# Loads at the head of a queue's turn, and two exchanged blocks on VectorE, in an attention kernel with a sparse feed-forward

## The diff under test

SyncE issues the loads of the context of group `t+3` and of the rows of group `t+5` as the first thing of turn `t`, ahead of the wait for the maxima and of the stacks; before, they stood behind the stacks. On VectorE, from turn 0 on, the split of the queries and the statistics of the rows of group `t+4` change places: the statistics run behind the first pair of row maxima, the split behind the third. In the turns before 0 that order is kept.

```diff
             for t in range(FIRST, LAST + 1):
+                if 2 <= t + 3 < GROUPS:
+                    load_ctx(t + 3)
+                if 3 <= t + 5 < GROUPS:
+                    load_x(t + 5)
                 if there(t + 1):
 
                     wait(sp, act_mT, 2 * t)
                     wait(sp, pe_col, 8 * (t - 1))
                     stack(t + 1, k_scratch, k_out, k_moved, True)
                     stack(t + 1, q_scratch, q_out, q_moved, False)
-                if 3 <= t + 5 < GROUPS:
-                    load_x(t + 5)
-                if 2 <= t + 3 < GROUPS:
-                    load_ctx(t + 3)
                 if there(t + 2):
                     write_parts(t + 2, k_parts, k_scratch, k_out, k_moved, gp_split)
                     write_parts(t + 2, q_parts, q_scratch, q_out, q_moved, dve_split)
...
+            def first_stats(g):
+                if there(g):
+                    wait(dve, x_in[g % 4], 16 * (g // 4 + 1))
+                    stats(g, st1, ag1, dve_st1, dve_ag1, gp_rs1, 4 * g)
+
...
                 if there(t):
                     row_max(t, 0)
                     row_max(t, 1)
-                if there(t + 2) and t >= FIRST:
-                    split_queries(t + 2)
+                if t < 0:
+                    if there(t + 2) and t >= FIRST:
+                        split_queries(t + 2)
+                else:
+                    first_stats(t + 4)
                 if there(t):
                     row_max(t, 2)
                     row_max(t, 3)
...
                 if there(t):
                     row_max(t, 4)
                     row_max(t, 5)
-                if there(t + 4):
-                    wait(dve, x_in[(t + 4) % 4], 16 * ((t + 4) // 4 + 1))
-                    stats(t + 4, st1, ag1, dve_st1, dve_ag1, gp_rs1, 4 * (t + 4))
+                if t < 0:
+                    first_stats(t + 4)
+                elif there(t + 2):
+                    split_queries(t + 2)
```

## The computation

```python
x = x + _L0_xattn_ref(_layernorm(x), ctx_1024, ctx_1024, Wq, bq, Wk, bk, Wv, bv, Wo, bo)
x = x + _L0_ffn_ref(_layernorm(x), weight, bias, ...)
# attention
q = (Q @ Wq.T + bq)   # 16 heads
k = (K @ Wk.T + bk)
v = (V @ Wv.T + bv)
attn = softmax(q @ k.T / sqrt(8))
out = (attn @ v) @ Wo.T + bo
# feed-forward: two gates, from grouped convolution, batch norm over all tokens, gelu, linear
score = softmax(gelu(batch_norm(conv(x))) @ lin_w.T + lin_b)
s_v, s_i = top_k(score, 32)
out_branch = (x @ weight) * (score where it is among the 32 largest, else 0)
in_branch = (x * (score_in where it is among the 32 largest, else 0)) @ weight
return out_branch + in_branch + bias
```

## The kernel as it stood

| what | value |
|---|---|
| time, median of 2 runs | 598.29 us (594.72 and 601.86) |
| profiled execution: its time, its span | 590.92 us, 589.0 us |
| busy over the span: DVE / PE / ACT / POOL | 468.1 / 415.0 / 375.9 / 281.5 us |
| DMA | 52.79 MB, mean 90 GB/s |
| first stack read of a turn on SyncE, nine in a row | 113.36, 130.69, 147.71, 164.43, 182.66, 200.69, 218.78, 235.48, 251.66 us |
| window 60 to 340 us: SyncE's stack issues in the chain that ended last | 39.1% |
| the same: transfers of the context in that chain | 14.5% |

### Profiler output for the unedited kernel

One profiled execution on the slowest core, in us unless ns is written; L12 is line 12 of the kernel. 1 busy time (PEld: TensorE's weight loads), 2 busy tenths in 40 slices (PEclk: granted clock), 3 DMA queues, 4 the chain that ended last, 5 costly groups with the idle time before them and its releaser, 6 DMA issues.

```text
span 589.0 us, 15570 instructions
## 1 busy us (share of the span) xinstructions
PE 415.0 (70%) x5186; PEld 321.1 (55%) x5186; DVE 468.1 (79%) x2221; ACT 375.9 (64%) x1060; POOL 281.5 (48%) x346
## 2 busy tenths in 40 slices
PE   3444789888888989898998376776666666666432
PEld 1223677666766767776885155555555555555321
DVE  7626685778885868977775099999999999999990
ACT  2412565767765758776765696776666666666652
POOL 7442344544543544543211105666666666666665
PEclk9996797999997989999999555555555555555555
DMA  5776766678767668767700000000000000000000
GB/s 133 139 185 161 166 136 151 175 178 199 159 153 170 156 172 197 173 135 165 164 13 3 0 1 2 18 31 21 21 19 20 18 20 18 18 20 19 18 19 18
DMA packets 138680, 52.79 MB, mean 90 GB/s; under 512 B 105114, under 2 KB 130907, under 8 KB 137051
## 3 DMA queue, kind: packets, MB, share of 16 engines
q1 hardware_dynamic: 136424, 51.27, 36.1%
q10 hardware_dynamic: 2176, 0.52, 0.5%
HBM read 34.47 MB, written 16.78 MB: 87 GB/s over the span
## 4 chain that ended last, share of the span: by engine, by line
DVE 42%; SPq 21%; PE 14%; DMA 11%; issue 6%; ACT 3%; POOL 2%; POOLq 0%; ACTq 0%; DVEq 0%
DVE kst L854 21%; SPq L268 20%; DVE top_next L845 12%; DMA cT<-in_ctxT_dram 8%; DVE top_first L845 4%; PE ps_proj L373 3%; PE ps_pv L324 2%; PE ps_col L309 2%; DMA qst<-mT 2%; DMA k_scratch<-k_parts 1%; PE ps_row L353 1%; PE ps_proj L379 1%; SPq L219 1%; ACT x2n L545 1%; DVE m L732 1%
## 5 line engine op out<-in xcount | busy, mean ns | idle before, releaser
L732 DVE TENSOR_REDUCE m<-ps_row 128x8 f32<-128x512 f32 x128 | 82.1, 684 | 25.4 <-PE ps_row L353 24.9
L854 DVE MATCH_REPLACE8 kst<-top_next,kst 128x128 f32<-128x128 f32 x384 | 101.6, 290 | 0.0
L540 ACT ACTIVATE pT<-ps_col 128x512 f32<-128x512 f32 x128 | 68.7, 590 | 33.8 <-PE ps_col L309 33.8
L845 DVE MAX8 top_next<-kst 128x8 f32<-128x128 f32 x384 | 78.6, 290 | 0.0
L324 PE MATMUL ps_pv<-vx,pT 128*64 128x18 f32 x2048 | 75.7, 216 | 0.0
L324 PEld LDWEIGHTS ps_pv<-vx,pT 128*64 128x64 f32 x2048 | 69.3, 145 | 6.7 <-issue 3.8
L867 POOL TENSOR_SCALAR ve<-ag 128x4 f32<-128x4 f32 x32 | 7.2, 226 | 132.2 <-DVE ag L724 131.5
L514 PE MATMUL ps_proj<-wf_sb,x2T 128*128 128x128 f32 x128 | 33.2, 441 | 45.8 <-ACT x2T L676 45.8
L514 PEld LDWEIGHTS ps_proj<-wf_sb,x2T 128*128 128x128 f32 x128 | 28.5, 327 | 52.2 <-ACT x2T L676 52.2
L545 ACT ACTIVATE x2n<-xr,nm,rs 128x128 f32<-128x128 f32 x128 | 52.6, 495 | 2.5 <-POOL nm L874 2.5
L309 PEld LDWEIGHTS ps_col<-qst,kst 100*128 100x128 bf16 x1024 | 35.0, 100 | 20.1 <-issue 12.1
(11 more groups left out here) (99 smaller groups left out, 1090.7 us busy)
## 6 DMA issues: line engine op xcount, KB each, us to landing
k_scratch<-k_parts SPq DMA_DIRECT2D x32, 192.0 KB, 3.7
q_scratch<-q_parts SPq DMA_DIRECT2D x32, 192.0 KB, 3.8
kst<-k_scratch SPq DMA_DIRECT2D x32, 192.0 KB
qst<-q_scratch SPq DMA_DIRECT2D x32, 192.0 KB
xr<-in_x_dram SPq DMA_DIRECT2D x16, 256.0 KB, 4.2
cT<-in_ctxT_dram SPq DMA_DIRECT2D x16, 256.0 KB, 4.1
kst<-k_scratch SPq DMA_DIRECT2D x32, 128.0 KB
qst<-q_scratch SPq DMA_DIRECT2D x32, 128.0 KB
```

The costliest lines, as they stand in the source:

```text
L540: act.activation(pT[:, b % PT_RING, :, :], ps_col[b % 2][:, :, :], ACT.Exp, scale=SCALE).then_inc(act_exp, 1)
L732: dve.tensor_reduce(m32[:, b // 4, :, 4 * j:4 * j + 4].rearrange("q a h -> q h a"), ps_row[b % 2][:, :, :, :], AX.X, ALU.max).then_inc(dve ...
L845: ins = dve.max(top[:, n, :], src)
L854: ins = dve.match_replace(picked[s][:, p, cols], top[:, n, :], src, PICKED)
```

## Expected

The prediction took a loop through SyncE's queue and the context's landing as the bound, with the key parts' landing close behind. 13 turns at 1.06 + 0.3 to 0.5 us, some 18 us off 598.3, gave 581 us, range 571 to 595.

## On the chip

The kernel now needs 5.2% less time.

| | before | after |
|---|---|---|
| median | 598.22 us (10 runs, 592.33 to 607.45) | 566.34 us (11 runs, 559.01 to 571.98) |
| ratio | | 0.948, 95% interval 0.9433 to 0.9527 |
| span of the profiled execution | 589.0 us | 564.7 us |

The change is faster by 5.2%, more than the 2.9% forecast and outside the range of 571 to 595 us.

What follows compares the result with a forecast made beforehand.

Steps and rivals of the forecast that it cites:

- The loop: Attention phase, SyncE's queue: each turn pays stacks, context landing (3.88 us), key projection (1.14 us) and maxima copy in series; 16.0 us.
- The next bound: SyncE's wait for key parts to land in scratch, 26.6 us in 13 turns, comes next once the context's landing leaves.
- the saving per turn: Attention turns: 1.06 us from the wait for the maxima's copy plus 0.3 to 0.5 us, over 13 turns.
- a shorter landing: Key parts land in scratch sooner without 0.5 MB of loads ahead in SyncE's queue; estimated half a microsecond.
- the sum: 13 attention turns at 1.06 + 0.3 to 0.5 us, some 18 us off 598.3, gives 581 us.
- The exchange: VectorE: adds no work, removes a short wait for queries, but query parts are written later; neutral within some tenths.
- The other side: Loads ahead delay the stacks' landing past the next score matmuls: 1 us in 13 turns, 611 us; slower, chance 0.09.

## Review

### Why the prediction was too cautious

The main cause of the outcome: before the change every turn of the attention phase ran through one loop, the maxima's copy, twelve stack reads issued by SyncE, the context's load behind them, its landing (about 4 us), the key projection, the turning of the maxima, and again their copy. Moving both loads to the head of SyncE's turn, without the exchange on VectorE, took 570.91 us against 600.65 us on the same chip (ratio 0.951, 0.9445 to 0.9578); the whole change gave 0.948 (0.9433 to 0.9527). The exchange without the loads gave 1.009. Moving the loads the other way, behind the writes, gave 1.019.

**The loop was right.** It was named as the bound, and that the landing would leave the path. The trace after has no wait of TensorE for the context (10.3 us before, between 60 and 340 us), and SyncE's stack issues fell from 39.1% to 5.2% of the chain in the attention phase.

**The next bound was wrong, and the saving per turn came out by luck.** The step that failed in the mechanism is the one that took the key parts' landing in scratch as the floor: SyncE had waited 26.6 us in 13 turns for it before it waited for the maxima, so that only 1.06 us per turn was to be had, and 0.3 to 0.5 more by a shorter landing. After the change that wait is 1.6 us in all, 1.9 us less per turn. Two things took it away, where the prediction counted one, and that one too low. The key parts land sooner, 3.0 us after their issue instead of 3.7 (median), since neither load is ahead of them. And the time in which SyncE waited for them is now filled: the two loads are issued behind the writes of one turn and ahead of the stacks of the next, so SyncE spends on their issue (1.2 us in the turn from 190 us on: 0.58 and 0.61) what it had waited. With the context alone at the head the wait for the key parts was still 17.4 us in 14 turns, and the ratio 0.964 instead of 0.951. Against this fall stand two costs that the sum did not have: SyncE's issues of a turn went from 13.7 to 14.6 us (why they take longer is not shown), and it waited 5.4 us in all for query parts. So over the 13 turns that the sum counted, the stacks took 204.0 us instead of 224.2 us, 20.2 us or 1.55 us per turn, inside the 1.36 to 1.56 us that the terms give. That is luck: errors of opposite sign nearly cancel.

With 0.25 MB of rows ahead of them the key parts landed after 3.8 us, with the 0.5 MB of both loads after 3.7 us, and with neither after 2.9 to 3.0 us. The Trainium skill, DMA: Bandwidth & Descriptors, section "Queues, rings and completion order", says that on each DMA engine the descriptors of a queue are consumed in the order of its ring. The landing times agree in that loads ahead delay the key parts; twice the bytes ahead did not delay them more.

**Two turns were left out of the sum.** The time fell out of the range by what the sum did not hold. The prediction took 13 turns, those in the view of waits between 60 and 340 us. The stacks of 16 groups make 15 intervals, and the first two, put at nothing, gained 8.4 us: the second to the fourth stack reads came at 36.57, 50.49 and 65.86 us after, at 38.57, 58.71 and 76.86 us before. There too a context transfer, of 4.51 us from 32.89 us on, stood on the chain that ended last.

**The saving was read in one execution and taken off another number.** The trace read was of an execution of 590.92 us; the saving was taken off the median of 598.3, whose executions are 7.3 us longer. The trace after (566.7 us) lies at its median. From the first two spans come 24.3 us: 28.6 us of turns, less 4.1 us behind them and 0.2 us at the start. With the 7.3 us this makes up the 31.9 us between the medians within 0.3 us. Without it the time would have been inside the range: 24.3 us off 598.2 is 573.9 us. Where a median execution spends its 7.3 us, no trace shows. A second trace of the kernel before, 602.89 us on another chip, has turns of 18.19 instead of 17.35 us and the same time behind them.

**The granted clock was not looked at.** In those 13 turns TensorE's mean granted clock was 0.94 in the trace read, 0.87 in the second trace of before, and 0.98 after. From the fifth stack read on, the turns with a clock of 1.00 had a mean length of 16.77 us before (five turns, the last one, which has less to do, left out) and of 15.45 us after (nine), 1.3 us less; more than that was saved in the first two turns and in most of those that had a lower clock before. Over the ten turns from the fifth stack read to the fifteenth, the four traces in which the context's load stands behind the stacks (two of before, the exchange alone, the loads behind the writes) have 0.88 to 0.97, the three with it at the head 0.98 to 0.99. So part of what the move brings goes with a clock that stays up; whether it stays up because TensorE no longer waits for the context was not tested.

**The exchange was rightly called neutral beside the loads; alone it brought nothing.** Without the loads it is 0.9% slower, and SyncE waited 26.2 us for query parts that came late; that this wait is the reason is not shown, as its turns (18.23 us) are no longer than those of the second trace of before. With the loads the same wait is 5.4 us. That it does not change the time there is shown only within the intervals; it may bring or cost a few microseconds.

**The other side did not come.** The loads ahead of the stacks did not delay their landing: between 60 and 310 us TensorE waited for a query stack 1.2 us in all.

**What follows the last stacks was put at nothing.** It took 310.2 us after and 306.1 us before, 4.1 us that the change lost again. The feed-forward is not the reason: from the first search for the largest gates to the end, every trace has 249.9 us. The 4 us lie in the last turns of the attention phase, and they go with TensorE's granted clock. The 15 us behind the last stacks, after and before (columns as in the turn above: length, PE, PEld, DVE, ACT, POOL, granted clock, DMA share, GB/s):

```profile
254.50:270.00 15.50, 15.50 (x266) 13.61 (x263) 8.27 (x25) 7.23 (x16) 2.93 (x5) 0.67 0.53 108
282.89:298.00 15.11, 14.38 (x338) 12.41 (x334) 11.82 (x35) 9.73 (x22) 2.93 (x5) 1.00 0.55 112
```

After, TensorE was busy for 0.08 us of the two from 252 us on, then ran at a granted clock of 0.50 from 256 to 262 us without a pause. The exchange alone and the context alone have such a stretch behind their last stacks and 310.2 us too; the loads alone, the loads behind the writes and the two traces of before stay at 1.00 there and have 305.4 to 306.3 us. Each is one execution, so how often a kernel meets it is not known.

### What to carry to other kernels

When a transfer's landing closes a loop between a queue and an engine, look for an earlier point in that queue's program where its buffer is already free; a load that is needed a turn later need not stand behind the transfers of this turn. A wait that stands next to the one removed is not a floor: ask what the move does to that wait itself, which transfers no longer stand ahead of it and what work now fills it. Count every turn that the loop runs through, the first ones too. And take a saving off the execution that it was read in, not off a median 7 us away, and lay the granted clock of two traces side by side before their difference is given to the change.

### What the runs showed of the hardware

A cast on VectorE took three times as long where GpSimd ran an addition beside it. In the kernel after (line, count, then duration in ns: least, median, most):

```profile
L769 DVE CAST q_parts<-q_rest x13: 426/1380/1383, 60.2 to 250.1; 128x512 bf16<-128x512 f32 x13
```

In one turn there the cast runs from 201.74 to 203.13 us and GpSimd's addition of the bias row from 201.04 to 202.83 us, so the cast ends 0.30 us behind it. With the loads alone moved, the cast (at 205.49 us in one turn) is far from that addition (at 212.14 us):

```profile
L769 DVE CAST q_parts<-q_rest x13: 426/426/429, 58.3 to 252.6; 128x512 bf16<-128x512 f32 x13
```

And the addition on GpSimd, in the kernel after, 1.27 us before (median):

```profile
L889 POOL TENSOR_TENSOR xr<-xr,bo_row x14: 1267/1794/1800, 54.3 to 266.4; 128x512 f32<-128x512 f32 x14
```

Both instructions are longer there (by 0.95 and 0.52 us). In the kernel before it was the first cast of the split that met GpSimd's split of the keys (1.04 us at the median, 0.42 us after), so the exchange moved the collision more than it added one, and VectorE's busy time in a turn went from 13.73 to 14.00 us. The Trainium skill, SBUF — State Buffer, section "Who interferes with whom", says that a cast on VectorE can run in a mode that takes the port pair it shares with GpSimd, and that whoever issues second then waits for the whole instruction. The longer cast agrees. The addition's own 0.52 us need not be the cast's doing: it began at 201.04 us, beside the subtraction that VectorE runs ahead of the cast (201.02 to 201.72 us). The waits themselves are not in the trace.

The key projection, two matmuls, took 1.14 us where the granted clock was 1.00 (at 249.63 us in the first trace of before), and 2.08 us where it was 0.50 (at 95.44 us in the second). These are the two levels of 2.4 and 1.2 GHz.
